# A conv and feed-forward block: tokens by row parity, conv3 with 128 tokens stationary, bias by bf16 matmuls, and small VectorE operations merged

**Profile.** How to read it: one execution, slowest core, us unless ns; L and a number is a source line. 1 busy time by engine, 2 the same in 40 slices (tenths; PEclk the granted TensorE clock), 3 DMA queues, 4 the chain that set the end, 5 groups by cost and what they waited for, 6 DMA issues and landing times.

```text
span 166.4 us, 4432 instructions; the slowest of 8 cores (164.6 to 166.4 us)
## 1 busy us (share of the span) xinstructions
PE 150.7 (91%) x1420; PEld 94.8 (57%) x1420; DVE 142.9 (86%) x598; ACT 113.9 (68%) x228; POOL 117.4 (71%) x286
## 2 busy tenths in 40 slices
PE   7978879898979999999999999999899999987950
PEld 3434345455356684747667574766566666765730
DVE  1488678999989899798989989795999899899982
ACT  3039973878777978797887878789675555555730
POOL 8568821752814979697896969799687999994700
PEclk9999999999999999999999999999999999999995
DMA  5567646255171231526163413214050202002174
GB/s 144 129 218 231 116 144 126 54 120 112 56 130 40 53 108 30 134 111 108 62 182 101 147 24 114 56 50 120 2 162 1 110 4 112 4 4 110 65 309 177
DMA packets 6726, 16.98 MB, mean 102 GB/s; under 512 B 944, under 2 KB 2992, under 8 KB 6704
## 3 DMA queue, kind: packets, MB, share of 16 engines
q1 hardware_dynamic: 6560, 16.56, 35.1%
q10 hardware_dynamic: 144, 0.15, 0.3%
HBM read 7.13 MB, written 6.42 MB: 81 GB/s over the span
## 4 chain that ended last, share of the span: by engine, by line
PE 56%; ACT 14%; DVE 10%; DMA 7%; issue 5%; POOL 4%; SPq 1%; ACTq 0%; DVEq 0%; POOLq 0%
PE p L424 12%; PE pm L494 10%; PE p L494 8%; DMA x_sb<-x_dram 7%; PE p L441 5%; PE pt L380 4%; PE p L399 4%; PE ph L481 4%; ACT zt_sb L651 4%; PE p L526 3%; POOL z_sb L884 3%; ACT win L665 3%; PE pt L540 2%; ACT h_sb L677 2%; DVE stats L1008 2%
## 5 line engine op out<-in xcount | busy, mean ns | idle before, releaser
L870 POOL TENSOR_SCALAR o_sb<-o_sb,rs_sb 128x128 f32<-128x128 f32 x98 | 49.7, 519 | 0.2
L884 POOL TENSOR_SCALAR z_sb<-x_sb,rs_sb 128x128 f32<-128x128 f32 x60 | 34.8, 592 | 2.7 <-POOL rs_sb L858 2.7
L424 PE MATMUL p<-win,late_sb 128*32 128x448 f32 x336 | 34.3, 539 | 0.9 <-DMA win<-win 0.9
L854 POOL TENSOR_SCALAR rs_sb<-stats 128x14 f32<-128x14 f32 x19 | 4.6, 240 | 33.9 <-DVE rs_sb L1054 33.9
L677 ACT ACTIVATE h_sb<-p,bn_bias,bn_scale 64x448 f32<-64x448 f32 x28 | 20.2, 722 | 9.1 <-PE p L424 8.6
L1008 DVE BATCH_NORM_STATS2 stats<-x_sb 128x6 f32<-128x256 f32 x56 | 21.6, 414 | 5.3 <-DMA x_sb<-x_dram 5.3
L441 PE MATMUL p<-w_sb,h_sb 128*64 128x128 f32 x392 | 24.5, 276 | 1.5 <-ACT h_sb L677 1.2
L441 PEld LDWEIGHTS p<-w_sb,h_sb 128*64 128x64 f32 x392 | 21.1, 137 | 5.3 <-ACT h_sb L677 5.3
L710 ACT ACTIVATE h_sb<-ph 123x512 f32<-123x512 f32 (+1 forms) x38 | 19.9, 523 | 6.1 <-PE ph L481 5.4
L665 ACT ACTIVATE win<-p,bn_bias,bn_scale 64x448 f32<-64x448 f32 x28 | 20.2, 722 | 2.9 <-PE p L399 2.4
L424 PEld LDWEIGHTS p<-win,late_sb 128*32 128x32 f32 x336 | 10.7, 109 | 19.9 <-issue 19.7
(11 more groups left out here) (105 smaller groups left out, 253.5 us busy)
## 6 DMA issues: line engine op xcount, KB each, us to landing
out_dram<-o_sb SPq DMA_DIRECT2D x14, 448.0 KB, 2.7
x_sb<-x_dram SPq DMA_DIRECT2D x13, 448.0 KB, 5.0
win<-win SPq DMA_DIRECT2D x24, 114.0 KB, 2.3
late_sb<-late_dram SPq DMA_DIRECT2D x1, 544.0 KB, 5.2
win<-win SPq DMA_DIRECT2D x4, 85.5 KB, 2.4
x_sb<-x_dram SPq DMA_DIRECT2D x1, 256.0 KB, 3.2
x_sb<-x_dram SPq DMA_DIRECT2D x1, 192.0 KB, 5.3
early_sb<-early_dram ACTq DMA_DIRECT2D x1, 145.0 KB, 3.4
```

What stands on the lines that cost most here:

```text
L424: last = nc.tensor.matmul(p2[32 * b:32 * b + 32, 0:NH].rearrange("p (k a) -> p k a", k=NK), v2_sb[:, h, dx + 1, HALF * o:HALF * o + HALF], ...
L870: last = nc.gpsimd.tensor_scalar(o_sb[:, v, j], o_sb[:, v, j], rs_sb[:, w, 2, NJ + j:NJ + j + 1], rs_sb[:, w, 1, NJ + j:NJ + j + 1], ALU.m ...
L884: last = nc.gpsimd.tensor_scalar(z_sb[:, v, j], x_sb[:, v, j], rs_sb[:, v, 0, j:j + 1], rs_sb[:, v, 1, j:j + 1], ALU.mult, ALU.add)
```

**Starting point.**

- median of 3 runs: 167.41 us (167.23 to 168.62)
- span of the profiled execution: 166.4 us on the slowest core, 164.6 to 166.4 us over the cores
- PE busy: 150.7 us (91%), 1420 matmul records
- DVE busy: 142.9 us (86%), 598 instructions
- ACT busy: 113.9 us (68%), 228 instructions
- POOL busy: 117.4 us (71%), 286 instructions
- chain of waits, by engine: PE 56%, ACT 14%, DVE 10%, DMA 7%, issue 5%, POOL 4%

**Reference program.**

```python
x = x + conv_block(ln_c(x))          # x: 32 x 56 x 56 x 128, fp32
#   h = relu(bn1(conv1x1(x, w1)))    # 128 -> 64
#   h = relu(bn2(conv3x3(h, w2)))    # 64 -> 64, 32 groups of 2
#   h = bn3(conv1x1(h, w3))          # 64 -> 128
#   return relu(h + x)
t = tokens(x)                        # one token is one pixel, 128 channels
t = t + ffn(ln_t(t))
#   flags = t > 0.5; four 16-way first-hit decodes (nibbles)
#   m_add = mark & op_add; m_sub = mark & ~op_add & op_sub
#   y = two 3-layer 40-wide MLPs (add, sub) at two positions, chosen by m_add, m_sub
#   res_lo, res_hi = clip(round(y), 0, 15); carry = round(y) > 0.5
#   out += 2 * one_hot(res_lo) at 32, 2 * one_hot(res_hi) at 36, carry at 40, where active
```

**Patch.** Tokens are laid out so that the two row parities of a group are two blocks of 448 tokens across the 7 tiles, not halves of each tile. h2 is then written by one ScalarE operation of 128 partitions. conv3 takes 128 tokens as stationary for six tiles, and 64 twice for the middle one; the partitions of the other parity meet zero weights, which the host places in a w3 twice as wide. The bias enters PSUM first, by two bf16 matmuls of ones against the bias split into three bf16 rows, and conv3 accumulates on it. On VectorE the selection and the rounding are rewritten with fewer operations: two fewer in the features of a group and two fewer in post.

```diff
                 def conv3(g):
-                    v = g % RING
-                    pe.wait_ge(h2_ready, 2 * (g + 1))
                     if g == 0:
                         pe.wait_ge(setup_steps, CONV3_SETUP)
                     if g >= 1:
                         pe.wait_ge(x1_steps, 2 * g - 1)
+                    for lo, hi in ((0, 512), (512, NT)):
+                        nc.tensor.matmul(p3[:, lo:hi].rearrange("p (j c) -> p j c", c=C), ones_bf[:],
+                                         bias3[:, None, :].to_broadcast([P, (hi - lo) // C, C]), start=True, stop=True, skip_group_check=True)
+                    pe.wait_ge(h2_ready, g + 1)
                     for j in range(NJ):
                         for o in range(NO):
-                            last = nc.tensor.matmul(p3[CM * o:CM * o + CM, P * j:P * j + P], h2_sb[:, j, o], w3_sb[:, o],
-                                                    start=True, stop=True)
+                            lo, hi = max(P * j, NH * o), min(P * (j + 1), NH * (o + 1))
+                            if lo < hi:
+                                last = nc.tensor.matmul(p3[lo - P * j:hi - P * j, P * j:P * j + P], h2_sb[:, lo - NH * o:hi - NH * o], w3_sb[:, o],
+                                                        start=False, stop=True, skip_group_check=True)
                     last.then_inc(c3_psum, 1)
...
                 def h2_out(g):
...
-                    for o in range(NO):
-                        rows = slice(CM * o, CM * o + CM)
-                        nc.scalar.activation(h2_sb[rows, :, o].rearrange("p j (a k) -> p j a k", k=NK),
-                                             p2[rows, 0:NH].rearrange("p (k j a) -> p j a k", k=NK, j=NJ), ACT.Relu,
-                                             scale=bn_scale[rows, BN_SCALE2:BN_SCALE2 + 1],
-                                             bias=bn_bias[rows, BN_SCALE2:BN_SCALE2 + 1]).then_inc(h2_ready, 1)
+                    nc.scalar.activation(h2_sb[:].rearrange("p (j a k) -> p j a k", j=NJ, k=NK),
+                                         p2[:, 0:NH].rearrange("p (k j a) -> p j a k", k=NK, j=NJ), ACT.Relu,
+                                         scale=bn_scale[:, BN_SCALE2:BN_SCALE2 + 1],
+                                         bias=bn_bias[:, BN_SCALE2:BN_SCALE2 + 1]).then_inc(h2_ready, 1)
...
                 def features(g, part):
...
-                        nc.vector.tensor_tensor(m[:, :, 0], flags[:, :, 0], flags[:, :, 1], ALU.mult).then_inc(feat_steps, 1)
+                        nc.vector.tensor_tensor(m, each(flags[:, :, 0], 2), flags[:, :, 1:3], ALU.mult).then_inc(feat_steps, 1)
...
-                        nc.vector.tensor_tensor(notadd[:], flags[:, :, 0], m[:, :, 0], ALU.subtract).then_inc(feat_steps, 1)
+                        nc.vector.tensor_tensor(m[:, :, 1], m[:, :, 1], m[:, :, 0], ALU.is_gt).then_inc(feat_steps, 1)
...
-                        nc.vector.tensor_scalar(some[:], best[:], 0.0, None, ALU.is_lt).then_inc(feat_steps, 1)
...
-                        nc.vector.tensor_tensor(m[:, :, 1], notadd[:], flags[:, :, 2], ALU.mult).then_inc(feat_steps, 1)
...
                 def post(g, part):
...
-                        nc.vector.tensor_tensor(chosen, py[:, 0:NJ * YSTEP].rearrange("p (t n) -> p t n", n=YSTEP)[:, :, 0:NOUT].rearrange("p t (a s) -> p t a s", s=2),
-                                                      m[:, :, None, :].to_broadcast([P, NJ, 3, 2]), ALU.mult).then_inc(pick_steps, 1)
-                        nc.vector.tensor_tensor(on, m[:, :, 0], m[:, :, 1], ALU.add).then_inc(pick_steps, 1)
+                        nc.vector.tensor_scalar(yclip[:, g % 2], py[:, 0:NJ * YSTEP].rearrange("p (t n) -> p t n", n=YSTEP)[:, :, 0:NOUT],
+                                                0.0, float(NIBBLE - 1), ALU.max, ALU.min).then_inc(pick_steps, 1)
...
-    w3 = np.tile(f["w3"].reshape(CM, C), (NO, 1))
+    w3 = np.zeros((NO, CM, NO, C), np.float32)
+    for o in range(NO):
+        w3[o, :, o] = f["w3"].reshape(CM, C)
...
-GROUP_ORDER = (0, 2, 4, 6, 1, 3, 5, 7)
+GROUP_ORDER = (0, 2, 4, 5, 6, 1, 3, 7)
```

More of the change, by code:

```diff
@@ L94 @@
 N_RS = 3
-N_FEAT = 17
+N_FEAT = 15
 F_READ = 5
 F_OPEN = 4
-N_PICK = 2
-N_POST = 8
+N_POST = 7
 OPENED = range(1, 12)
@@ L114 @@
 L_W3 = L_V2 + 2 * 3 * 2 * HALF
-L_L0 = L_W3 + C
+L_L0 = L_W3 + NO * C
 L_L1 = L_L0 + 2 * 2 * U0
@@ L136, in build @@
         v2_sb = late_sb[:, L_V2:L_W3].rearrange("p (h d m) -> p h d m", h=2, d=3)
-        w3_raw = late_sb[:, L_W3:L_L0]
+        w3_raw = late_sb[:, L_W3:L_L0].rearrange("p (o c) -> p o c", o=NO)
         l0_raw = late_sb[0:FB, L_L0:L_L1]
@@ L144, in build @@
         bn_tmp = sb("bn_tmp", [P, 4])
-        diag = sb("diag", [P, 2 * C])
+        diag = sb("diag", [P, C])
         ones = sb("ones", [P, P])
+        ones_bf = sb("ones_bf", [P, P], BF16)
+        shift3 = sb("shift3", [P, 3], BF16)
+        shift3_rest = sb("shift3_rest", [P, 1])
+        bias3 = sb("bias3", [P, C], BF16)
         w3_sb = sb("w3_sb", [P, NO, C])
@@ L162, in build @@
         win = sb("win", [P, 2, WLEN])
-        h2_sb = sb("h2_sb", [P, NJ, NO, NH // NJ])
+        h2_sb = sb("h2_sb", [P, NH])
         o_sb = sb("o_sb", [P, RING, NJ, C])
@@ L192, in build @@
         both = sb("both", [P, 2, NJ, 3, 2])
[L193 to L197, removed]
+        yclip = sb("yclip", [P, 2, NJ, NOUT])
+        ynext = sb("ynext", [P, 2, NJ, NOUT])
+        target = sb("target", [P, 2, NJ, 3])
         hot = sb("hot", [P, 2, NJ, 2, NIBBLE])
@@ L252, in build @@
         post_steps = [sem(f"post_steps{n}") for n in range(2)]
-        BN3_DIAG = 3
-        CONV3_SETUP = BN3_DIAG + 1 + 2 * NO
-        N_SETUP = CONV3_SETUP + 9 + UNITS + 2
+        BN3_DIAG = 7
+        CONV3_SETUP = BN3_DIAG + 2
+        N_SETUP = CONV3_SETUP + 8 + UNITS + 2
         N_BN = 5
-        N_CLEARED = 7
+        N_CLEARED = 8
         BN_SCALE1, BN_SCALE2, BN_SCALE3 = 0, 2, 3
@@ L364, in spread_conv3 @@
                     pe.wait_ge(setup_steps, BN3_DIAG)
-                    nc.tensor.matmul(p3[:, 0:2 * C], ones[:], diag[:], start=True, stop=True).then_inc(bn3_psum, 1)
+                    nc.tensor.matmul(p3[:, 0:C], ones[:], diag[:], start=True, stop=True)
+                    nc.tensor.matmul(p3[0:3, 512:512 + C], shift3[:], ident_bf[:], start=True, stop=True).then_inc(bn3_psum, 1)
                 def transpose(g):
@@ L377, in transpose @@
                     if shown >= 0:
-                        pe.wait_ge(pick_steps, N_PICK * shown + 1)
+                        pe.wait_ge(pick_steps, shown + 1)
                     for j in range(NJ):
@@ L399, in conv1 @@
                             last = nc.tensor.matmul(p1[32 * b:32 * b + 32, 0:NH].rearrange("p (j a) -> p j a", j=NJ),
-                                                    w1_sb[:, HALF * h:HALF * h + HALF], zt_sb[:, v, :, 64 * o:64 * o + 64],
+                                                    w1_sb[:, HALF * h:HALF * h + HALF], zt_sb[:, v].rearrange("p j t -> p (j t)")[:, NH * o:NH * o + NH].rearrange("p (j a) -> p j a", j=NJ),
                                                     start=True, stop=True)
@@ L415, in conv2 @@
                         if g >= 1:
-                            pe.wait_ge(h2_ready, 2 * g)
+                            pe.wait_ge(h2_ready, g)
                     first = WSLOT * NK * v + WPAD + 2 * dx
@@ L534, in outputs @@
                     if g >= 1:
-                        pe.wait_ge(pick_steps, N_PICK * (g - 1) + 1)
+                        pe.wait_ge(pick_steps, g)
                     t = min(g + 7, GROUPS - 1)
@@ L832, in _ @@
                 nc.gpsimd.memset(feat[:], 0.0).then_inc(rings_cleared, 1)
-                nc.gpsimd.memset(h2_sb[:], 0.0).then_inc(rings_cleared, 1)
+                nc.gpsimd.memset(bias3[:], 0.0).then_inc(rings_cleared, 1)
+                nc.gpsimd.memset(ones_bf[:], 1.0).then_inc(rings_cleared, 1)
                 nc.gpsimd.memset(l0_sb[:], 0.0).then_inc(rings_cleared, 1)
@@ L944, in fold_conv3 @@
                     dve.wait_ge(bn_folded, N_BN)
-                    nc.vector.tensor_scalar(diag[:, 0:C], ident, bn_scale[:, BN_SCALE3:BN_SCALE3 + 1], None, ALU.mult).then_inc(setup_steps, 1)
-                    nc.vector.tensor_scalar(diag[:, C:2 * C], ident, bn_bias[:, BN_SCALE3:BN_SCALE3 + 1], None, ALU.mult).then_inc(setup_steps, 1)
+                    nc.vector.tensor_scalar(diag[:], ident, bn_scale[:, BN_SCALE3:BN_SCALE3 + 1], None, ALU.mult).then_inc(setup_steps, 1)
+                    nc.vector.tensor_copy(ident_bf[:], ident).then_inc(setup_steps, 1)
+                    shift = bn_bias[:, BN_SCALE3:BN_SCALE3 + 1]
+                    nc.vector.tensor_copy(shift3[:, 0:1], shift).then_inc(setup_steps, 1)
+                    dve.wait_ge(setup_steps, 4)
+                    nc.vector.tensor_tensor(shift3_rest[:], shift, shift3[:, 0:1], ALU.subtract).then_inc(setup_steps, 1)
+                    dve.wait_ge(setup_steps, 5)
```

(107 more changed lines are left out.)

4 lines of the change are left out of this document (removed).

**Predicted.** TensorE was taken to bound the kernel from about 60 us on, ScalarE's two h2 operations the fill before. Terms: 0.3 + 1.4 - 1.4 - 0.3 - 0.3 + 0.3 = 0.0 us; forecast 167.2 us, range 164.8 to 169.6.

**Outcome.** New time over old: 1.0209, so slower.

The change made the kernel slower by about 2%: 171.26 us (170.98 to 171.39, 4 runs) against 167.57 us, ratio 1.0209, 95% interval 1.018 to 1.0237. The profiled execution spans 169.1 us on its slowest core instead of 166.4 us.

The account below looks back on a forecast made before the run.

Parts of the forecast that it names:

- the six steady steps: Steps after the pipeline fill: to stay level or up to 0.1 us worse each, 0.3 us lost over six.
- The new conv3 streams as much as the old: conv3 on TensorE: 28 records of 64 stationary columns take 1.5 us, 14 full records 1.4 us.
- The bias matmuls at 0.40 us: Two new bias matmuls on TensorE, 896 bf16 columns: 0.40 us of new work a group.
- The bias matmuls fill the gap: Steady step: conv3 waits 0.28 us for h2; h2 comes 0.72 us sooner, and the bias matmuls fill that gap.
- The fill gaining 1.4 us by the earlier h2: While the pipeline fills: one h2 operation of 0.72 us fewer in the chain, gained twice, 1.4 us.
- 0.3 us from VectorE: While the pipeline fills: perhaps 0.3 us gained by the VectorE operations gone.
- Three or four last steps losing 0.40 us each: Where TensorE has no idle time left: three or four steps lose 0.40 us each, 1.4 us.
- The closing VectorE chain: End of the kernel: the VectorE chain is two operations shorter, gaining 0.3 us.
- the longer weight load: Weight load 64 KB longer, costing 0.3 us.
- The strongest way to slower: conv3: full-width fp32 weights don't hide behind 128 moving columns, 0.3 us more in ten groups, 170.5 us; slower by over 1%: 0.26.

**Why the prediction was wrong.**

**The main cause.** Per group conv3's stretch on TensorE grew from 1.68 us to 2.28 us, by 0.38 us of bias matmuls and 0.22 us of slower conv3, on the engine that sets the time. Taking out the bias matmuls alone brought the kernel from 171.3 to 166.7 us, taking out the split of the middle tile alone brought it to 166.7 us as well, both together to 165.1 us, while the VectorE rewriting alone on the old kernel took 167.1 us against 167.4. So the two costs are the whole loss, and the rest of the change gains 2.3 us.

**Which terms missed.** The terms were to cancel to 0.0 us (which gives 167.4 us; the forecast of 167.2 lies a little under its own sum). Measured between fixed points of TensorE's timeline, the fill (from the first conv2 to the first output transpose) lost 0.66 us where a gain of 1.7 was forecast, the six steady steps after it lost 1.08 where 0.3 was forecast, and the draining steps at the end 1.75 where 1.4 was.

**"The new conv3 streams as much as the old", 1.4 to 1.5 us: mis-sized, it took 1.90.** For the six full tiles the step held: full-width records come 0.11 us apart, their loads hidden, where the estimate had 0.10. It left out that the middle tile is taken in two 64-token halves. The array goes from one full-width stationary to two narrow ones and back, and at each change the next load waits instead of running ahead: PEld is idle for 0.12 us before the narrow loads and for 0.17 us behind them. With the tile as one full-width matmul conv3 took 1.56 us. The Trainium skill, "TensorEngine Tiling (Array Packing)", section "Tiling Modes", says that changing the tiling mode, other than changing the tile, drains TensorE. The trace agrees: 0.34 us for one excursion to 64 columns and back. The estimate also set the new conv3 against 1.5 us worked out from load spacing, where the old one takes 1.68 us in the chain.

**The bias matmuls at 0.40 us: right in size (0.38).**

**"The bias matmuls fill the gap" before conv3: half right.** In a steady step TensorE's idle time did take up 0.42 us of the 0.60 us of new work, and the bias alone fits in: with the bias kept and the split taken out a step took 9.51 us, against 9.65 us before. The gap ahead of conv3 was smaller than the 0.28 us of the forecast, which is the idle time of the weight loads. On TensorE itself conv3 began 0.41 us after layer 0 did (105.24 to 105.65), where in the changed kernel the bias matmuls begin 0.22 us after it (106.01 to 106.23): 0.19 us. The other 0.23 us lay behind conv3, where the output transpose waits for ScalarE. The slower conv3 was not counted, so 0.18 us a step came on top, 1.08 us over six, where 0.3 us was forecast.

**The fill gaining 1.4 us by the earlier h2, and 0.3 us from VectorE: failed.** It lost 0.66 us, the largest miss of the sum. The waits for ScalarE's second h2 operation were credited in full, and the bias matmuls and the longer conv3 were charged at nothing in the groups of the fill. The timeline of TensorE in the kernel before shows what was there to be gained:

```profile
38.44 0.96 PE L380 MATMUL pt<-early_sb,z_sb 128*128 128x128 f32 x7
40.06 1.75 PE L441 MATMUL p<-w_sb,h_sb 128*64 128x128 f32 x28 [0.67 <-ACT h_sb L677]
41.74 0.58 PE L399 MATMUL p<-zt_sb,early_sb 128*32 128x448 f32 x4
```

and the one after what was made of it:

```profile
38.52 0.98 PE L380 MATMUL pt<-early_sb,z_sb 128*128 128x128 f32 x7
39.34 0.54 PE L438 MATMUL p<-bias,ones_bf 128*128 128x512 bf16 x2
39.72 2.06 PE L446 MATMUL p<-w_sb,h_sb 128*128 128x128 f32 x16
41.71 0.58 PE L399 MATMUL p<-zt_sb,early_sb 128*32 128x448 f32 x4
```

ScalarE completes h2 0.63 us sooner (39.38 instead of 40.01), TensorE takes up conv3's bias at 39.34 where conv3 began at 40.06, the idle 0.67 us is gone, and conv1 (L399) still begins at 41.71 instead of 41.74. The bias and the longer conv3, 0.60 us, took what was freed. The first conv3 of the fill had no such idle time to use: from the first conv2 to the second TensorE took 5.72 us before (23.60 to 29.32) and 6.30 us after (23.05 to 29.35), 0.58 us lost outright; from there on the fill came out nearly level, 0.08 us longer. With neither bias nor split the fill took 34.27 us instead of 36.33, which is 1.40 us less than before; how much of that is the earlier h2, no run tells apart, as conv3 is also 0.12 us shorter there. With the VectorE rewriting alone it took 35.65 us against 35.67 before, so the 0.3 us from VectorE was not there.

**Three or four last steps losing 0.40 us each: right mechanism, wrong size.** Three lost 0.58 us each, 1.75 us, because the slower conv3 came on top of the bias.

**The ends.** The closing VectorE chain, two operations shorter, was to gain 0.3 us; it gained 0.25 us in the run with the VectorE rewriting alone. No run shows the 0.3 us for the longer weight load: the first conv2 began at 23.05 us instead of 23.60, and over the cores of one execution that start spreads by more than 1 us in both kernels.

**The strongest way to slower** was that full-width fp32 weights do not hide and conv3 takes 0.3 us longer. It had nearly the right time (170.5 us) and the right place, but by luck: the runs refute its mechanism, as 14 full-width records take 1.56 us.

**What to carry to other kernels.**

When the engine that sets the time gets new work, price it in full first, in every stage, and use idle time only once: a gap that the new work fills is not also a gain. Count how often a matmul sequence changes the width of its stationary; a single odd tile in the middle, taken in two halves, cost 0.34 us extra, as much as three full-width records. When a change holds several costs on one engine and a second engine has a floor just below, take the costs out one at a time and together: each alone can look like the whole loss.

**What the runs showed that was not expected.**

Conv3 in sixteen records, twelve full-width and four half-width, took longer (1.90 us) than in 28 half-width ones (1.68 us): it is the change of width that costs, 0.34 us there and back, and not the narrow records themselves. And ScalarE's part in the steady step, which set 9.65 us with two h2 operations a group, set 9.50 us with one, although the operations on the path from layer 0 to the output transpose are the same. In the run without bias and split ScalarE's next operation, the root of the layer norm's variance, begins 0.49 us after the start of the layer-0 relu (93.71 to 94.20), in the kernel before 0.62 us after it (105.66 to 106.28). In the kernel before the relu follows 0.06 us behind the second h2 operation; with one h2 operation it follows after 0.80 us of idle time. Why the root is taken up later in the kernel before, no run here tells apart.
